# TensorE's order within a slot of a mixture-of-experts pipeline: the down products directly behind the gate and up products

## What was changed

Within PE's slot the two calls that make down products move up: they now stand directly behind the gate and up products, and the turns of results, of gathered rows and of `h` follow them. No other engine's list is touched, and no wait is added or dropped.

```diff
                 if SHARED <= s < UNITS:
                     gate_up_mm(s, experts_of[pair])
+                if 0 <= s - 1 < SHARED:
+                    shared_down_mm(s - 1)
+                if SHARED <= s - 2 < UNITS:
+                    down_mm(s - 2, experts_of[s - 2 - SHARED])
                 for b in turned_back_in(s):
                     turn_back(b, s)
                 for b in turned_in(s):
                     turn_rows(b)
                 if SHARED <= s - 1 < UNITS:
                     turn_h(s - 1)
-                if 0 <= s - 1 < SHARED:
-                    shared_down_mm(s - 1)
-                if SHARED <= s - 2 < UNITS:
-                    down_mm(s - 2, experts_of[s - 2 - SHARED])
```

## The computation

```python
def _clamped_swiglu(x, wg, wu, wd):
    g = jnp.clip(x @ wg.T, -ALPHA, ALPHA)
    u = jnp.clip(x @ wu.T, -ALPHA, ALPHA)
    return jax.nn.silu(g) * u @ wd.T
...
_, idx = jax.lax.top_k(scores + expert_bias, K)
...
def body(acc, xs):
    wg, wu, wd, p = xs
    return (acc + p[:, None] * _clamped_swiglu(flat, wg, wu, wd), None)
out, _ = jax.lax.scan(body, jnp.zeros_like(flat), (gate_w, up_w, down_w, probs.T))
out = out + _clamped_swiglu(flat, shared_gate_w, shared_up_w, shared_down_w)
```

## The kernel as it stood

| what | value |
| --- | --- |
| time, median of three (lowest to highest) | 265.38 us (265.19 to 265.46) |
| the profiled execution's own time | 266.42 us |
| its span in the trace | 264.5 us |
| PE busy | 188.0 us (71%) |
| DVE busy | 189.5 us (72%) |
| ACT busy | 139.0 us (53%) |
| POOL busy | 79.6 us (30%) |
| PE line 519 on the chain that ended last | 22% of the span |
| PE busy from 160 to 170 us | 10.00 us of 10.00, granted clock 1.00 |
| PE busy from 170 to 180 us | 8.83 us of 10.00, granted clock 1.00 |
| ACT busy from 160 to 170 us | 7.27 us of 10.00 |

### One profiled run, no edit

The page is one execution under the profiler, slowest core; times in us unless marked ns, Lnnn a source line. Parts: engine busy times, 40 slices in busy tenths (PEclk is TensorE's granted clock), DMA queues, the critical chain, the costliest instruction groups (busy, mean ns, idle before and its releaser), DMA issues.

```text
span 264.5 us, 5115 instructions
## 1 busy us (share of the span) xinstructions
PE 188.0 (71%) x1464; PEld 147.3 (56%) x1464; DVE 189.5 (72%) x505; ACT 139.0 (53%) x337; POOL 79.6 (30%) x90
## 2 busy tenths in 40 slices
PE   0499990999998469755889989989989997100000
PEld 0235440478897357643778989869968995000000
DVE  2986777748879888986399789968876773105972
ACT  2688856727577623042136657654564566305563
POOL 0000005000001000017777773000745775725331
PEclk9999998569999957975699999999999999755555
DMA  7947654625555810003334330000221222349512
GB/s 189 340 188 205 187 156 153 189 65 144 179 156 159 292 68 0 0 4 99 99 103 112 105 105 20 4 4 2 79 83 68 94 93 72 113 137 354 189 59 99
DMA packets 17016, 31.54 MB, mean 119 GB/s; under 512 B 2528, under 2 KB 10080, under 8 KB 16992
## 3 DMA queue, kind: packets, MB, share of 16 engines
q1 hardware_dynamic: 13920, 22.84, 27.9%
q0 software_dynamic: 3072, 8.39, 10.0%
HBM read 24.93 MB, written 6.29 MB: 118 GB/s over the span
## 4 chain that ended last, share of the span: by engine, by line
PE 46%; DVE 24%; DMA 10%; ACT 8%; issue 7%; POOL 3%; SPq 1%; ACTq 0%; POOLq 0%; DVEq 0%
PE bank L519 22%; DMA front<-in_experts 6%; DVE w_lo L823 5%; PE bank L589 4%; PE bank L575 3%; PE bank L640 3%; PE bank L630 3%; PE bank L554 2%; PE bank L665 2%; PE bank L685 2%; DMA middle<-in_expand 2%; ACT w_hi L1281 2%; DMA w_hi<-choice_rows 1%; DVE rings L1113 1%; POOL choice_rows L485 1%
## 5 line engine op out<-in xcount | busy, mean ns | idle before, releaser
L823 DVE SCALAR_TENSOR_TENSOR w_lo<-front,w_hi 128x768 f16<-128x768 f32 x32 | 32.5, 1026 | 8.0 <-ACT w_hi L1281 8.0
L1281 ACT ACTIVATE w_hi<-front 128x768 f16<-128x768 f32 x32 | 26.8, 837 | 9.4 <-DMA front<-in_experts 9.2
L1113 DVE TENSOR_SCALAR rings<-bank 128x512 f32<-128x512 f32 x36 | 24.7, 688 | 9.3 <-PE bank L519 9.0
L1439 ACT ACTIVATE rings<-bank 128x256 f16<-128x256 f32 x32 | 12.3, 384 | 29.8 <-PE bank L685 29.7
L1444 ACT ACTIVATE middle<-bank 128x256 f32 x64 | 24.4, 381 | 4.5 <-ACT middle L1444 4.5
L519 PE MATMUL bank<-rings,w_hi 128*128 128x128 f16 x256 | 25.9, 219 | 0.4 <-ACT middle L1444 0.3
L485 POOL DMA_INDIRECT choice_rows<-logit_work,home x16 | 15.7, 983 | 34.1 <-DVE logit_work L1141 30.1
L519 PE MATMUL bank<-w_hi,oh 128*128 x128 | 23.7, 273 | 2.9 <-DVE rings L1113 2.0
L519 PE MATMUL bank<-rings,w_lo 128*128 128x128 f16 x128 | 23.7, 219 | 0.0
L519 PE MATMUL bank<-w_hi,logit_work 128*128 x128 | 23.6, 273 | 0.1
L460 POOL DMA_INDIRECT logit_work<-x_rows,token x16 | 16.0, 999 | 24.7 <-DVE token L1073 20.1
(11 more groups left out here) (188 smaller groups left out, 491.1 us busy)
## 6 DMA issues: line engine op xcount, KB each, us to landing
front<-in_experts SPq DMA_DIRECT2D x32, 384.0 KB, 3.5
w_hi<-choice_rows SPq DMA_DIRECT2D x8, 512.0 KB, 7.4
front<-in_x SPq DMA_DIRECT2D x2, 512.0 KB, 4.9
x_rows<-z_sb SPq DMA_DIRECT2D x8, 128.0 KB, 3.0
out<-front SPq DMA_DIRECT2D x8, 128.0 KB, 1.7
cst<-in_consts SPq DMA_DIRECT2D x1, 740.5 KB, 8.4
middle<-in_expand SPq DMA_DIRECT2D x1, 576.0 KB, 5.5
middle<-in_expand SPq DMA_DIRECT2D x1, 512.0 KB, 7.0
```

Of the source, the lines that this page charges most:

```text
L823: dve.scalar_tensor_tensor(out=w_lo[:, cols], in0=w_in[:, e % RING, :], scalar=UP, in1=w_hi[:, cols], op0=ALU.mult, op1=ALU.subtract).then ...
L1113: dve.tensor_scalar(gu[:, u % 2, :], source[:, :], most, -most, ALU.min, ALU.max).then_inc(clipped, 1)
L1281: act.activation(w_hi[:, e * WE:(e + 1) * WE], w_in[:, e % RING, :], ACT.Copy, scale=UP).then_inc(whi_ready, 1)
L1439: act.activation(hTs[:, u % 3, 0, :], bank[HT[u % 2]][:, 0:2 * P], ACT.Copy).then_inc(hth_ready, 1)
```

## A guess before measuring

The prediction took PE to set the pace, with a new wait on the loop through ACT: 265.4 us plus 16 us (27 x 0.6) of waits and net 1 us at the start gave 282.5 us, 8 times in 10 between 275 and 288.

## On the chip

Slower: a run takes 11.1% more time than it did.

The changed kernel takes 294.81 us (median of 4, 293.06 to 296.42); the kernel before takes 265.28 us (median of 4, 264.87 to 265.46). The ratio is 1.111, with a 95% interval of 1.103 to 1.120: slower by 29.5 us, where 17 us was forecast. The profiled execution took 293.31 us, its span is 291.5 us.

What follows compares the result with a forecast made beforehand.

Steps and rivals of the forecast that it cites:

- 17 us was forecast: Whole kernel: 16 us of new waits in the pairs plus net 1 us at the start, on top of 265.4 us.
- PE sets the pace over the pairs, and the change only moves its waits: Over most pairs: PE is busy without a break at granted clock 1.00, and the change takes no work from it.
- A wait of about 0.6 us in each slot, for ACT's second put, that repeats and is not made good: Pairs: gate and up products end at 162.37, down products can't begin before 162.84 plus about 0.13 us, in each slot.
- before the change the put was always through in time: Pairs, kernel before: PE's down (0.67 us) and gate and up products (1.31 us) covered ACT's run, so y_put was always there.
- The down products take 0.67 us, before as after: Pairs: down products counted at 0.67 us from the trace before (161.06 to 161.73), with no added time in the sum.
- the 0.13 us that were allowed: Pairs: estimated semaphore time from the end of ACT's second put to the start of PE's down products.
- 27 slots that wait: Pairs: some 30 slots have the wait, three or four hide it behind loading experts' numbers; 27 x 0.6 = 16 us.
- the 282.5 us: Whole kernel: the forecast time, 265.4 + 17 us.
- About 1 us at the start, as the first turn of rows comes behind a shared down product: Start: first pair staged some 2 us later, about 0.8 us comes back as shared down products fill a gap; net 1 us.
- The way to the other side, that ACT gets ahead of PE and the wait vanishes: Pairs: puts run early enough, no wait, and the filled gap leaves 264.5 us; chance of faster 0.04, within 0.2% 0.03.

## Afterwards

### Why the prediction was wrong: the wait was right, the sequencer's work behind it was left out

The cause of the loss is a loop, and it costs twice. In each slot of the pipeline (one unit of two steps) the down products wait until ACT has put away, that is copied out of PSUM, the results that hold their bank, and ACT does so only after it has copied the hidden values `h`, which waits for PE's transpose. With the down products moved ahead of the transpose, PE has only its 1.31 us of gate and up products left to do while ACT's run takes 2.00 us from the issue of the transpose, and the slot grew from 2.64 to 3.71 us. With nothing but the transpose moved up ahead of the down products again, the kernel took 266.01 us instead of 294.81. The wait itself is 0.61 us of the 1.07 us. The other 0.46 us come from PE's sequencer, which makes the addresses of the down products' weights and can no longer do it ahead of time: with fixed addresses in the down products the kernel took 279.92 us.

Point by point:

- *PE sets the pace over the pairs, and the change only moves its waits.* The place is right: 26.9 of the 27.0 us between the spans of the two profiled executions are in the pairs, at a granted clock of 1.00. That only waits would change is wrong, by the third point.
- *A wait of about 0.6 us in each slot, for ACT's second put, that repeats and is not made good.* Right, and about the right size: 0.71 us in the slot read. With the down products at fixed addresses the gap was 0.61 us and the slot 3.25 us, 0.61 us over the slot before. With ACT's puts moved ahead of its copy of `h` the gap vanished, and the kernel took 272.22 us. One reading behind it was too simple, that before the change the put was always through in time. For PE's products it was (they waited 0.3 us over all the pairs). PE's sequencer did wait for it: in 13 of the 30 pairs that have this wait, its first address instruction starts 0.13 us after the put's end, and in the slot read that is 0.71 us ahead of the first product, which is its lead. This lead is what the change took.
- *The down products take 0.67 us, before as after.* This is the step that failed: the prediction counted 0.67 us from the trace of before and gave the down products no term of their own in the sum. They took 1.01 us after the wait, and they started 0.24 us after the put instead of the 0.13 us that were allowed. The twelve products come in four groups of three, and each group needs its weights' address from a register, which PE's sequencer works out just ahead of it (two instructions of 46 and 32 ns). With a lead of 0.71 us before the change these instructions ran while the array was busy with earlier products, and the twelve took 0.67 us. That isn't so in all of the kernel before: in a slot where the lead was 0.27 us it took 0.95 us to the next product, and only half of the 32 units have 0.70 us or less (in some of the others PE's next product had a wait of its own). In the changed kernel the lead is 0.10 us in 28 of 32 units: a sequencer that is held by a wait until the array is free or nearly so comes to the same instructions between the products. With fixed addresses in the down products the twelve took 0.67 us again, they started 0.14 us after the put, and the kernel took 279.92 us: 14.9 us less. That idle time of the array is not the cause is shown by the kernel with ACT's puts first: no gap, a lead of 0.17 us, and still 0.93 us for the twelve.
- *27 slots that wait.* Right: 27 waits of the down products for the put stand in the trace, 18.2 us in all where 27 x 0.6 = 16 us were forecast. With the missing 0.46 us (3.71 - 3.25) in 27 slots the sum becomes 282.5 + 12.4 = 294.9 us, against 294.81 measured. That it meets to 0.1 us is luck, since two deviations cancel: with the addresses fixed the kernel took 2.6 us less than the 282.5 us, and the addresses were worth 14.9 us between the medians, not 12.4. The two profiled executions bear out the size better. From the first of the twelve products to PE's next one it takes 31.7 us over all units of the changed kernel and 21.4 us with fixed addresses, and 27 later starts of 0.10 us make 2.7 us more: 13.0 of the 13.3 us between the spans (291.5 and 278.2 us).
- *About 1 us at the start, as the first turn of rows comes behind a shared down product.* Right in kind, and somewhat more: with the shared expert's down products alone moved ahead of the turns, the kernel took 266.58 us against 265.11, 1.5 us.
- *The way to the other side, that ACT gets ahead of PE and the wait vanishes.* It didn't. ACT's copy of `h` waited for the transpose 60.8 us in all, in every one of the 32 pairs; an engine in a loop can't get ahead of the one that it waits for.

That the sequencer is the place of the extra time also goes with a page: the Trainium skill, in "Perfetto Trace Analysis", section "Sequencer Loop", says that a sequencer pushes engine instructions into a queue, whereas it starts to execute control instructions itself. The trace agrees as far as it goes: it lists the address instructions under PE's sequencer with 46 and 32 ns each, apart from the products.

Not settled: the changed kernel's four runs fall into two groups, 293.1 to 293.3 and 296.3 to 296.4 us. The 18 runs of the kernel before spread over 2.5 us too, but without such a gap. The mean granted clock on record goes with them, 0.870 and 0.863 for the two shorter runs, 0.853 and 0.854 for the two longer; only one of the shorter has a trace, so where the clock differed, and whether that is the cause, isn't shown. Nor was the kernel before run with fixed addresses, so how much of the 14.9 us it would gain too is open.

### What to carry to other kernels

Before moving work on an in-order engine, look for what other engines start on the work that it moves past. The length of their run, from that start to the semaphore that comes back, has to fit into what this engine still does in between; if it doesn't, the difference is paid in every turn of the loop. And a wait that is put directly ahead of instructions whose addresses come from registers can cost more than the gap that it makes, here 0.46 us more in a slot: the sequencer loses its lead, and address work that ran behind earlier products appears between the next ones. Either order can be right, if what the loop needs first goes first: the transpose ahead of the down products on PE brought back 28.8 us, the puts ahead of the copy on ACT 22.6 us.

### What the runs showed of the hardware that was not expected

Work of PE's sequencer can set the time while the granted clock is 1.00 and the array has no idle gap ahead. Twelve products of 128 columns took 0.67 us when the sequencer had a lead of 0.71 us or no addresses to make, 0.93 us with one of 0.17 us, when a wait let go shortly before the array was free, and 1.01 us with one of 0.10 us, when it let go after. With a lead of 0.27 us, in the kernel before, a part of the stretch (0.11 us) was there already. The mean time of one down product on the profile's page hardly shows it (227 ns in the changed kernel against 219 ns before; the ends are modelled, and the products overlap); the distance between starts does. From the end of ACT's put to PE's first product it took 0.14 us with a fixed address and 0.24 us with one from a register.
